# A gated cross-attention and ternary feed-forward block on eight cores: bias rows moved within SBUF, three scalars on GpSimd, new orders

### What does this kernel compute?

```python
h  = layernorm(x)                                   # no gain
a  = mha(h, h, h, s_w*, s_b*, mask = tgt)           # 16 heads of 16
h1 = ln1(h + a)
a  = mha(h1, ctx, ctx, c_w*, c_b*, mask = src)
h2 = ln2(h1 + a)
f  = relu(h2 @ ff_w1 + ff_b1) @ ff_w2 + ff_b2
x1 = x + tanh(g_xattn) * ln3(h2 + f)
# 8-bit activations, ternary weights
q  = act_quant(layernorm(x1))                       # scale 127 / max|row|
z  = silu(q @ wq(w_gate)) * (q @ wq(w_up))
out = x1 + tanh(g_ffn) * (act_quant(z) @ wq(w_down))
```

### What was edited?

1. The two fp16 parts of the biases were written to DRAM by two DMAs and read back as the rows of `brows` by a third. Each part is now written straight into its row of `brows` by one DMA, as soon as it is split.
2. `hcg`, `kap` and `od`, three 128 x 1 values for each of the four (group, batch) pairs, are computed on GpSimd (POOL) instead of VectorE (DVE), with semaphores of their own. GpSimd uses two one-column operations for the first two and one for the third.
3. The lists of all five engines, the banks of many steps and the list of unused matmuls are replaced. The unused matmuls are 59 before and 52 after.

```diff
                 if what == "rows":
-                    eng.wait_ge(u_split, 2)
+                    eng.wait_ge(u_const, N_FIRST + 1)
                     for q, part in enumerate((bhi, blo)):
-                        eng.dma_start(brow_dram[q].rearrange("(r c) -> r c", c=P), part).then_inc(u_rows, 16)
-                    eng.wait_ge(u_const, N_FIRST + 1)
-                    eng.wait_ge(u_rows, 32)
-                    eng.dma_start(brows[0:2, :], brow_dram).then_inc(u_brow, 16)
+                        eng.wait_ge(u_split, q + 1)
+                        eng.dma_start(brows[q:q + 1, :], part).then_inc(u_brow, 16)
...
# VectorE, E.quant and E.Q2
-                    if g == 0:
-                        eng.wait_ge(u_late, 3)
-                    eng.tensor_scalar(hcg[:, k:k + 1], am1[:, k:k + 1], kg[:, 0:1], None, ALU.mult).then_inc(q_small, 1)
-                    eng.wait_ge(q_small, 4 * v - 1)
-                    eng.scalar_tensor_tensor(kap[:, k:k + 1], hcg[:, k:k + 1], ku[:, 0:1], am1[:, k:k + 1], ALU.mult,
-                                             ALU.mult).then_inc(q_small, 1)
...
-                    eng.tensor_scalar(od[:, k:k + 1], t2[:, :], kd[:, 0:1], None, ALU.mult).then_inc(small2, 1)
...
# GpSimd
+            def quantised(st_, kind, k):
...
+                if kind == "quant":
+                    eng.wait_ge(q_small, 2 * v - 1)
+                    if g == 0:
+                        eng.wait_ge(u_late, 3)
+                    eng.tensor_scalar(hcg[:, k:k + 1], am1[:, k:k + 1], kg[:, 0:1], None, ALU.mult).then_inc(gu_scale, 1)
+                    eng.wait_ge(gu_scale, 2 * v - 1)
+                    eng.tensor_scalar(kap[:, k:k + 1], hcg[:, k:k + 1], ku[:, 0:1], am1[:, k:k + 1], ALU.mult,
+                                      ALU.mult).then_inc(gu_scale, 1)
+                if kind == "Q2":
+                    eng.wait_ge(small2, 2 * v - 1)
+                    eng.tensor_scalar(od[:, k:k + 1], t2[:, :], kd[:, 0:1], None, ALU.mult).then_inc(od_ready, 1)
...
# ORDER, only the beginnings of four of the five lists
     "PE": """
-        0:Ap.T 0:Ap.Q 0:Ap.K 0:Ap.V 0:set.bv.0 1:Ap.T 1:Ap.Q 1:Ap.K 0:set.bv.1 0:A.smax.0.0 0:A.smax.0.1
+        0:Ap.T 0:Ap.Q 0:Ap.K 0:Ap.V 0:Bp.V 0:set.bv.0 1:Ap.T 1:Ap.Q 1:Ap.K 0:A.smax.0.0 0:A.smax.0.1
...
     "ACT": """
-        0:set.zero.0 0:set.zero.1 0:Ap.T 0:set.w.0 0:set.bv.0 0:set.zero.2 0:set.w.1 0:Ap.Q 0:Ap.V
-        0:set.gate 0:Ap.K 1:Ap.T 0:set.zero.3 0:set.bv.1 0:set.w.5 1:Ap.Q 1:Ap.K 0:A.M.0 0:A.scores.0.0
+        0:set.zero.0 0:set.w.0 0:Ap.T 0:set.w.1 0:set.bv.0 0:Ap.Q 0:Ap.V 0:Ap.K 0:set.zero.1 0:Bp.V
+        0:set.bv.1 1:Ap.T 0:set.w.4 0:set.zero.2 1:Ap.Q 1:Ap.K 0:set.zero.3 0:A.M.0 0:A.scores.0.0
...
     "DVE": """
-        0:set.rows 0:Ap.norm 0:set.w.0 0:set.w.1 0:Ap.N 0:set.w.5 0:Ap.Q 1:Ap.norm 1:Ap.N 0:Ap.V 0:Ap.K
-        0:set.mask 1:Ap.Q 0:set.bv.0 0:A.smax.0.0 0:A.smax.0.1 0:A.smax.0.2 0:A.smax.0.3 0:A.smax.1.0
+        0:set.rows 0:Ap.norm 0:Ap.N 0:set.w.0 0:set.w.1 1:Ap.norm 1:Ap.N 0:Ap.Q 0:Ap.V 0:set.w.4 0:Ap.K
+        0:set.bv.0 0:Bp.V 0:set.mask 1:Ap.Q 0:A.smax.0.0 0:A.smax.0.1 0:A.smax.0.2 0:A.smax.0.3 1:Ap.K
...
     "SP": """
-        0:set.rows 0:set.load.2 0:set.load.x 0:set.load.4 0:set.load.6 0:Ap.inQ 0:Ap.inK 0:set.load.8
-        1:Ap.inQ 1:Ap.inK 0:set.load.ln 0:set.load.cx 0:set.bv.0 0:set.bv.1 0:set.load.10 0:set.load.9
+        0:set.load.x 0:set.rows 0:set.load.4 0:set.load.2 0:set.load.6 0:Ap.inQ 0:Ap.inK 1:Ap.inQ
+        0:set.load.9 0:set.bv.0 1:Ap.inK 0:set.load.8 0:set.load.cx 0:set.bv.1 0:set.load.ln
...
```

More of the change, by code:

```diff
@@ L95 @@
     "A": """
-        A.M.0 B.M.0 B.O.0 Bp.Q Bp.V C.F.0.0 C.F2.0 C.T.1 E.DN.1.0 E.GU.0.0 E.GU.0.2 E.GU.1.1 E.GU.1.2
-        E.TQ.0 E.TQ.1 set.bv.0 set.mean.1
+        A.M.1 A.O.1 A.W.1 Ap.K Ap.T B.M.1 Bp.K Bp.T C.F.0.0 C.T.1 E.DN.0.1 E.DN.0.2 E.DN.1.1 E.GU.0.0
+        E.GU.1.2 E.TQ.0
     """,
     "B": """
-        Ap.Q Ap.V B.W.1 Bp.K C.F.1.1 C.T.0 E.DN.0.0 E.DN.0.1 E.DN.0.2 E.DN.1.2 set.bv.1
+        A.W.0 Ap.Q B.W.0 B.W.1 Bp.V C.F.1.1 C.F2.0 C.T.0 E.GU.0.3 E.GU.1.1 E.GU.1.3 E.TQ.1 set.bv.1
+        set.mean.2
     """,
     "C": """
-        A.M.1 A.O.0 A.O.1 A.W.0 A.W.1 Ap.K Ap.T B.M.1 B.O.1 B.W.0 Bp.T C.F.0.1 C.F.1.0 C.F2.1 E.DN.1.1
-        E.GU.0.1 E.GU.0.3 E.GU.1.0 E.GU.1.3 set.mean.0 set.mean.2
+        A.M.0 A.O.0 Ap.V B.M.0 B.O.0 B.O.1 Bp.Q C.F.0.1 C.F.1.0 C.F2.1 E.DN.0.0 E.DN.1.0 E.DN.1.2
+        E.GU.0.1 E.GU.0.2 E.GU.1.0 set.bv.0 set.mean.0 set.mean.1
     """,
@@ L127 @@
-        0:E.DN.0.1 1:E.GU.0.0 1:E.GU.0.1 1:E.GU.0.2 0:E.DN.0.2 1:E.GU.0.3 0:E.DN.1.0 1:E.TQ.1 0:E.DN.1.1
-        1:E.GU.1.1 1:E.GU.1.0 0:E.DN.1.2 1:E.GU.1.3 1:E.GU.1.2 1:E.DN.0.0 1:E.DN.0.1 1:E.DN.0.2
-        1:E.DN.1.0 1:E.DN.1.1 1:E.DN.1.2
+        0:Ap.T 0:Ap.Q 0:Ap.K 0:Ap.V 0:Bp.V 0:set.bv.0 1:Ap.T 1:Ap.Q 1:Ap.K 0:A.smax.0.0 0:A.smax.0.1
+        0:A.smax.0.2 0:A.smax.0.3 0:set.bv.1 0:A.M.0 0:A.smax.1.0 0:A.smax.1.1 0:A.scores.0.0
+        0:A.smax.1.2 0:A.smax.1.3 0:A.M.1 0:A.scores.0.1 1:Ap.V 0:A.values.0.0 0:A.scores.1.0 0:Bp.K
@@ new lines @@
+        0:A.values.0.1 0:A.scores.1.1 1:A.smax.0.0 1:A.smax.0.1 0:A.O.0 0:A.values.1.0 1:A.smax.0.2
+        1:A.smax.0.3 0:A.W.0 1:A.M.0 0:A.values.1.1 1:A.smax.1.0 0:A.O.1 1:A.smax.1.1 0:A.W.1
+        1:A.scores.0.0 1:A.smax.1.2 1:Bp.V 0:Bp.T 1:A.scores.0.1 0:set.mean.0 1:A.smax.1.3 0:Bp.Q
+        1:A.M.1 1:A.scores.1.0 1:A.values.0.0 1:A.values.0.1 1:A.scores.1.1 1:Bp.K 1:A.O.0 0:B.smax.0.0
+        0:B.smax.0.1 1:A.values.1.0 0:B.smax.0.2 0:B.smax.0.3 1:A.values.1.1 0:B.M.0 1:A.W.0 1:A.O.1
@@ new lines @@
+        0:B.scores.0.0 1:A.W.1 0:B.scores.0.1 0:B.smax.1.0 0:B.smax.1.1 0:set.mean.1 1:Bp.T 0:set.mean.2
+        0:B.smax.1.2 1:Bp.Q 0:B.smax.1.3 0:B.values.0.0 0:B.M.1 0:B.values.0.1 0:B.scores.1.0 0:B.O.0
+        0:B.W.0 0:B.scores.1.1 1:B.smax.0.0 1:B.smax.0.1 1:B.smax.0.2 1:B.smax.0.3 0:B.values.1.0
+        1:B.M.0 1:B.smax.1.0 1:B.smax.1.1 1:B.scores.0.0 0:B.values.1.1 1:B.smax.1.2 0:C.T.0
+        1:B.smax.1.3 0:B.O.1 1:B.scores.0.1 0:C.F.0.0 0:C.F.0.1 0:B.W.1 1:B.values.0.0 1:B.values.0.1
@@ new lines @@
+        0:C.F2.0 1:B.O.0 0:C.T.1 1:B.W.0 1:B.M.1 0:C.F.1.0 0:C.F.1.1 1:B.scores.1.0 0:C.F2.1 0:E.TQ.0
+        1:C.T.0 0:E.GU.0.0 1:B.scores.1.1 0:E.GU.0.1 1:B.values.1.0 0:E.GU.0.3 0:E.GU.0.2 1:C.F.0.0
+        1:C.F.0.1 1:B.values.1.1 1:C.F2.0 1:B.O.1 1:B.W.1 0:E.TQ.1 0:E.DN.0.0 0:E.DN.0.1 0:E.GU.1.0
+        1:C.T.1 0:E.GU.1.1 1:C.F.1.0 1:C.F.1.1 0:E.GU.1.2 1:C.F2.1 0:E.GU.1.3 1:E.TQ.0 1:E.GU.0.0
+        1:E.GU.0.3 1:E.GU.0.1 1:E.GU.0.2 0:E.DN.0.2 0:E.DN.1.0 0:E.DN.1.1 1:E.TQ.1 1:E.GU.1.0 1:E.GU.1.1
@@ L130 @@
+        1:E.GU.1.2 0:E.DN.1.2 1:E.GU.1.3 1:E.DN.0.1 1:E.DN.0.0 1:E.DN.0.2 1:E.DN.1.0 1:E.DN.1.1
+        1:E.DN.1.2
     """,
     "ACT": """
-        0:set.zero.0 0:set.zero.1 0:Ap.T 0:set.w.0 0:set.bv.0 0:set.zero.2 0:set.w.1 0:Ap.Q 0:Ap.V
-        0:set.gate 0:Ap.K 1:Ap.T 0:set.zero.3 0:set.bv.1 0:set.w.5 1:Ap.Q 1:Ap.K 0:A.M.0 0:A.scores.0.0
-        0:set.w.8 0:set.w.4 0:A.M.1 0:A.scores.0.1 0:Bp.K 0:A.scores.1.0 0:Bp.V 0:A.scores.1.1 0:A.O.0
-        1:Ap.V 1:A.M.0 0:A.O.1 1:A.scores.0.0 0:set.abs.0 1:Bp.V 0:Bp.T 1:A.scores.0.1 0:Bp.Q 0:set.w.9
@@ L136 @@
[L136 to L140, removed]
@@ L141 @@
-        1:C.F.0.0 1:C.F.0.1 0:E.TQ.1 0:E.GU.1.0 0:E.Q2.0 1:C.T.1 0:E.DN.0.0 1:C.F.1.0 1:C.F.1.1
-        0:E.GU.1.2 1:E.TQ.0 1:E.GU.0.0 0:E.Q2.1 0:E.DN.0.1 1:E.GU.0.2 0:E.DN.1.0 1:E.TQ.1 0:E.DN.1.1
+        0:set.zero.0 0:set.w.0 0:Ap.T 0:set.w.1 0:set.bv.0 0:Ap.Q 0:Ap.V 0:Ap.K 0:set.zero.1 0:Bp.V
+        0:set.bv.1 1:Ap.T 0:set.w.4 0:set.zero.2 1:Ap.Q 1:Ap.K 0:set.zero.3 0:A.M.0 0:A.scores.0.0
+        0:set.w.5 0:A.M.1 0:A.scores.0.1 0:set.gate 1:Ap.V 0:A.scores.1.0 0:Bp.K 0:A.scores.1.1 0:A.O.0
@@ new lines @@
+        0:set.w.8 1:A.M.0 0:set.w.9 0:A.O.1 1:A.scores.0.0 0:set.abs.0 0:Bp.T 1:A.scores.0.1 1:Bp.V
+        0:Bp.Q 1:A.M.1 0:set.scale.0 1:A.scores.1.0 0:set.abs.1 1:A.scores.1.1 1:Bp.K 0:set.clip.0
+        1:A.O.0 0:B.M.0 1:A.O.1 0:B.scores.0.0 0:set.abs.2 0:B.scores.0.1 1:Bp.T 0:set.scale.1 1:Bp.Q
+        0:B.M.1 0:set.scale.2 0:B.O.0 0:B.scores.1.0 0:set.clip.1 0:B.scores.1.1 0:set.clip.2 1:B.M.0
+        1:B.scores.0.0 0:C.T.0 0:B.O.1 1:B.scores.0.1 0:C.F.0.0 0:C.F.0.1 1:B.O.0 0:C.T.1 1:B.M.1
@@ L143 @@
+        0:C.F.1.0 0:C.F.1.1 1:B.scores.1.0 0:E.TQ.0 1:C.T.0 0:E.GU.0.0 1:B.scores.1.1 0:E.GU.0.2
+        1:C.F.0.0 1:C.F.0.1 0:E.Q2.0 1:B.O.1 0:E.TQ.1 0:E.DN.0.0 0:E.DN.0.1 0:E.GU.1.0 1:C.T.1 1:C.F.1.0
+        1:C.F.1.1 0:E.GU.1.2 1:E.TQ.0 1:E.GU.0.0 0:E.Q2.1 1:E.GU.0.2 0:E.DN.1.0 1:E.TQ.1 0:E.DN.1.1
         1:E.GU.1.0 1:E.Q2.0 1:E.GU.1.2 1:E.DN.0.0 1:E.DN.0.1 1:E.Q2.1 1:E.DN.1.0 1:E.DN.1.1
@@ L145 @@
     "DVE": """
-        0:set.rows 0:Ap.norm 0:set.w.0 0:set.w.1 0:Ap.N 0:set.w.5 0:Ap.Q 1:Ap.norm 1:Ap.N 0:Ap.V 0:Ap.K
-        0:set.mask 1:Ap.Q 0:set.bv.0 0:A.smax.0.0 0:A.smax.0.1 0:A.smax.0.2 0:A.smax.0.3 0:A.smax.1.0
```

(59 more changed lines are left out.)

19 lines of the change are left out of this document (12 added, 7 removed).

### Where does the old version spend its time?

How to read it: one execution, slowest core, us unless ns; L and a number is a source line. 1 busy time by engine, 2 the same in 40 slices (tenths; PEclk the granted TensorE clock), 3 DMA queues, 4 the chain that set the end, 5 groups by cost and what they waited for, 6 DMA issues and landing times.

```text
span 173.7 us, 3930 instructions; the slowest of 8 cores (170.8 to 173.7 us)
## 1 busy us (share of the span) xinstructions
PE 142.7 (82%) x1512; PEld 107.5 (62%) x1517; DVE 120.0 (69%) x317; ACT 98.3 (57%) x130; POOL 66.4 (38%) x113
## 2 busy tenths in 40 slices
PE   0067679899999899899878799999997889976773
...
DVE  2500773867566865978754775699799999999871
ACT  2983274069563886997988668218622254243532
POOL 7540540015972194577182755713651111110000
PEclk9999978999999999999999999999999999999999
DMA  4669589947996009569007000000000000000101
GB/s 112 167 162 277 107 117 285 124 81 208 230 333 85 3 14 150 204 213 145 8 4 120 0 4 4 0 6 0 0 4 0 4 0 0 2 4 0 60 0 60
DMA packets 8026, 14.31 MB, mean 82 GB/s; under 512 B 1456, under 2 KB 6214, under 8 KB 7369
## 3 DMA queue, kind: packets, MB, share of 16 engines
...
## 4 chain that ended last, share of the span: by engine, by line
PE 34%; DVE 18%; issue 15%; ACT 14%; DMA 13%; POOL 3%; SPq 1%; DVEq 0%; POOLq 0%; ACTq 0%
DMA late<-in_w_down 5%; DMA late<-in_pairs 4%; PE lin_B L707 4%; PE lin_A L707 3%; ACT ehi L1052 3%; PE st L856 2%; ACT late L1012 2%; PE st L858 2%; ACT e L1050 2%; PE lin_C L715 2%; PE lin_A L715 2%; DMA brow<-e 2%; PE lin_C L707 2%; POOL lrs L1444 2%; PE lin_B L715 2%
## 5 line engine op out<-in xcount | busy, mean ns | idle before, releaser
L1455 POOL TENSOR_TENSOR elo<-e,ehi 128x256 f16<-128x256 f32 x64 | 41.8, 685 | 39.3 <-ACT ehi L1052 39.3
L1444 POOL TENSOR_TENSOR lrs<-lve,neghalf 128x1 f32<-128x1 f32 (+1 forms) x18 | 10.9, 607 | 42.6 <-DVE lve L1178 42.5
L856 PE MATMUL st<-stk_Q,stk_K 128*128 128x128 f16 x128 | 16.9, 219 | 0.1
L1216 DVE TENSOR_REDUCE nm_A<-smax 128x4 f32<-128x512 f32 x16 | 10.7, 687 | 7.0 <-PE smax L826 6.8
L856 PEld LDWEIGHTS st<-stk_Q,stk_K 128*128 128x128 f16 x128 | 12.4, 98 | 0.8 <-ACT ehi L1052 0.4
L826 PEld LDWEIGHTS smax<-stk_K,stk_Q 128*128 128x128 f16 x128 | 9.8, 98 | 4.8
L826 PE MATMUL smax<-stk_K,stk_Q 128*128 128x128 f16 x128 | 12.3, 219 | 0.0
L1216 DVE TENSOR_REDUCE nm_B<-smax 128x4 f32<-128x512 f32 x16 | 10.4, 685 | 1.6 <-PE smax L826 1.4
L1050 ACT ACTIVATE e<-st 128x1024 f32<-128x1024 f32 x8 | 8.2, 1019 | 5.7 <-PE st L858 5.7
L875 PE MATMUL av<-vhi_all,ehi 128*128 128x17 f16 x128 | 11.3, 171 | 0.0
L878 PE MATMUL av<-vhi_all,elo 128*128 128x17 f16 x128 | 11.2, 170 | 0.0
...
## 6 DMA issues: line engine op xcount, KB each, us to landing
...
```

The costliest lines, as they stand in the source:

```text
L856: eng.matmul(dst, stk[st_.g, "K"][:, h, tok], stk[st_.g, "Q"][:, h, tok], start=(s == "B"), stop=False, skip_group_check=True)
L1216: eng.tensor_reduce(nm[s][:, b, 4 * part:4 * part + 4], smax[(turn - 1) % 2][:, :].rearrange("p (h k) -> p h k", h=4), AX_X, ALU.max, nega ...
L1444: eng.tensor_tensor(lrs[n][:, a:b], lve[n][:, a:b], neghalf[:, 0:b - a], ALU.pow).then_inc(ln_rstd[n], 1)
L1455: eng.tensor_tensor(elo[:, (k - 1) % NE, at], e32[:, (k - 1) % 2, at], ehi[:, (k - 1) % NE, at], ALU.subtract).then_inc(elo_ready, 1)
```

### How long did it take before?

| | before |
|---|---|
| median time | 175.4 us |
| profiled execution: its time, its span | 175.54 us, 173.7 us (cores 170.8 to 173.7) |
| PE busy | 142.7 us (82%) |
| DVE busy | 120.0 us (69%) |
| ACT busy | 98.3 us (57%) |
| POOL busy | 66.4 us (38%) |
| chain that ended last | PE 34%, DVE 18%, issue 15%, ACT 14%, DMA 13% |

### What was expected?

It took loads and in-order lists to bound the opening, TensorE 30 to 60 us, VectorE from 120 us on. The sum was 175.4 - 2.2 (opening) - 1.3 (VectorE) = 171.9 us, range 169.0 to 175.3 us.

### What happened to the run time?

Faster: a run takes 0.59% less time than it did.

The changed kernel takes 174.6 us (median of 20 runs), the kernel before beside it 175.79 us. The ratio is 0.9941, with an interval of 0.9918 to 0.9964: 1.0 us faster where 3.5 us were forecast. That is 0.6 per cent faster (0.36 to 0.82). The direction is the forecast one, but the gain is less than a third of the predicted one.

A forecast was written before the change was run, and what follows sets the result against it.

The forecast's parts named there:

- VectorE's freed time: Where VectorE is the limit, from 120 us: moving four pairs (1.5 us) and four od (0.6 us) saves 1.3 of 2.1 us.
- the new lists: Whole kernel: the new orders and banks were counted as nothing on balance.
- the step on the opening: Before the first scores: bias rows without the DRAM detour save 2.2 us, which passes through as TensorE is full behind.
- The 3 us: Opening: without the second leg, GpSimd's start on brows_qk, at 10.79 us before, should come some 3 us sooner.
- The strongest case against: Before the first scores: added projection waits for a late weight load, new orders cost a mid-kernel wait; about 177 us.

The follow-up runs named there:

- the second profile: The changed kernel taken again as it is, beside the changed kernel with both edits on one chip: 173.76 us, ratio 0.9939 to the kernel before.

### Why was the prediction right in direction and wrong in size?

The prediction was a sum: 2.2 us from the opening, 1.3 us from VectorE's freed time, nothing from the new lists, 3.5 us in all, for 171.9 us. Measured were 1.0 us (ratio 0.9941, 0.9918 to 0.9964; taken again 0.9939). The time of 174.6 us lies within the range of 169.0 to 175.3 us, but the step on the opening failed, and two of the others were off in size. The faster kernel is in part luck: the middle of the kernel gave 1.0 us that the sum had put at nothing.

**The main cause is the step on the opening, that the bias rows would arrive some 3 us sooner because one leg of their way is gone.** The way of the rows is shorter by a leg, but the new list of SyncE also issues a load of 256 KB ahead of it, and three loads of 512 KB right behind. With that, GpSimd's copy of the rows began at 9.3 to 12.8 us where it had begun at 10.0 to 11.1 us. PE waited for it inside its first projection, 3.19 us on core 0 and 1.0 to 2.7 us on six others. The first scores came 0.3 us sooner instead of 2.2 us; over three profiles of this opening and two of the old one it was 0.9 us, with the copy no sooner than before (medians of the cores 11.1, 10.2 and 10.3 us against 10.4 and 10.6 us). Issuing the rows ahead of that one load, two words exchanged in one list, brought the ratio from 0.994 to 0.984, with the copy at 8.1 us instead of 12.84 us on core 0 and at 8.7 us in the median, and the first scores at 27.3 us. With the detour through DRAM put back into the changed kernel the ratio was 0.9947 (0.9913 to 0.9982), so in the order that the change chose, no worth of the direct way can be told. In the old order, where the rows go first, the direct way alone gave 0.994. The prediction counted a transfer by its legs and did not ask what stood in the queue around it, although the diff shows the new order.

The 3 us were also too many for the leg itself. In the kernel before, the read-back was issued at 8.53 us and the copy began at 10.79 us, 2.3 us later; with the rows first in the queue and the direct way the copy began 1.3 us (old lists) and 1.7 us (new lists) sooner in the median of the cores. Nor did the weight loads wait until the rows were back, as the prediction had it. SyncE held them only until the first leg had landed, and issued them right behind the read-back:

```profile
8.53 0.22 SPq L639 DMA_DIRECT2D brows<-brow  x1
8.79 0.36 SPq L609 DMA_DIRECT2D w_AVO<-in_pairs  x1
...
9.67 0.43 SPq L609 DMA_DIRECT2D late<-in_pairs  x1
```

The Trainium skill, in "DMA: Bandwidth & Descriptors", section "Queues, rings and completion order", says that each DMA engine takes a queue's descriptors in ring order, and that the increment of the semaphore lands only after every earlier write of that engine. The traces are in line with the first part: the same rows, issued at 4.05 us, were usable at 12.84 us behind the 256 KB and at 8.11 us ahead of them, on core 0. No run here separates the write of the rows from the increment.

**A second cause was not in the prediction at all: the clock at the end.** With the new lists the granted clock falls near the end on many cores, to its lower level, 1.2 instead of 2.4 GHz. In the first profile this was core 0 alone, the slowest of the eight. On core 0 of the second profile it was 0.78 in the window from 150 to 157 us, in which PE was busy for 4.73 of 7 us, and 0.72 from 163 to 169 us; the last product took 1.79 us instead of 1.03 us, and the end 32.4 us instead of 29.9 us with ten unused matmuls added and the rows moved ahead. In five profiles of kernels with the new lists and without added matmuls, the end took 31.1 to 32.6 us on the 13 cores with such a fall and 30.0 to 30.3 us on the 27 others. A mean clock below 0.989 was found on 65 of 152 cores of the compared executions, with a mean span of 171.9 us against 170.7 us for the others. The time is that of the slowest of eight cores, and in 16 of the 19 executions that was one of the 65. In the kernel before it was 15 of 376 cores. That kernel has a fall too, but an early one: seven of its eight profiled cores show 0.83 from 20 to 30 us, for a mean of 0.990, and its end took 30.1 to 30.2 us on all eight. Ten unused matmuls in the gaps, in the otherwise unchanged new kernel, left no such core in 40 and gave 0.987. Both edits together, the rows first and the matmuls, gave 0.977 (4 such cores in 48; on the one of them that was profiled the fall came in the opening, and the end took 29.9 us), which is 2.6 us below the changed kernel beside it (171.2 and 173.76 us) and 3.9 us below the kernel before. That is near the 3.5 us forecast, but made up otherwise: 2.4 us in the opening, 1.0 us in the middle and 0.2 us at the end, by the profiles. How the 2.6 us divide is less sure, as the intervals of the single edits overlap; by the ratios of each edit alone it is 1.8 us for the rows (0.0104 of 175.6 us) and 1.3 us for the clock (0.0075 of 175.5 us), together somewhat more than the 2.6 us.

The Trainium skill, in "TensorE: Matmul & The Clock Gate", section "HAM oscillation — how this bites in real kernels", describes a kernel whose waits between short groups of matmuls make the clock fall again and again. The trace agrees in the windows just named, where the clock fell twice; here PE waited for VectorE and ScalarE, up to 1.3 us at a time on that core. The added matmuls took the falls away.

**VectorE's freed time was over-rated.** The prediction read a stretch with VectorE busy for 22.67 of 25 us as bound by it, and booked 1.3 of 2.1 us. In the same window PE was busy for 22.39 us, so the row did not single VectorE out. Moving the three scalars alone gave a ratio of 0.9972 (0.9935 to 1.0009), about 0.5 us, and the end of that kernel is 29.9 us against 30.1 us. On core 0 its busy time fell by 2.5 us, but its waits for PE and ACT rose from 1.2 to 2.6 us. That the freed time is worth anything is not shown; most of it came back as waits for inputs that were not ready sooner.

**The new lists were counted as nothing, without a reason, and came out near that by luck.** They brought a gain and two losses that partly cancel; the losses are the order of the loads and the clock at the end, told above. The gain is in the middle: from the first scores to the middle of the first feed-forward product of the last batch the new lists take 111.4 us and the old ones 112.4 us, 1.0 us less. As the scalars alone leave this stage at 112.3 us, it is the lists, banks and unused matmuls that gave it; which of the three is not shown.

The strongest case against, the added projection that waits for a late weight load, did not happen: in the changed kernel it runs at 21.02 us, right behind the projection ahead of it.
